# Attention in groups of four sequences, with each head's score rows on one half of the partitions

## The edit

- A group has 4 sequences instead of 2; the loops are unrolled (no loop registers), the stacks are a ring of 3 groups instead of 4.
- A head's stack rows lie on one half of the partitions (62 or 64 rows); heads 0 to 7 use the lower half, 8 to 15 the upper. The `ps_s` matmuls of a bank and the `ps_t` matmuls of a bank on the other half are issued in turn, one by one.
- 12 stack DMAs per group of 4 instead of per group of 2, each row twice as long; four DMAs of row maxima per group of 4.
- The values of two banks are written to one bank of the weighted output (`start`/`stop` across two matmuls), so the copy of the output and its transposes are made once per two sequences, half as many.
- Splitting of the maxima moves from VectorE to GpSimd; the normalised rows move from VectorE to ScalarE; the output bias becomes one TensorE matmul per group, and the residual one VectorE addition.
- VectorE adds the distance penalty in 2.5 of 4 banks on average instead of 2.

```diff
-GS = 2
+GS = 4
-RING = 4
+RING = 3
+HALF = P // 2
+HH = H // 2
-ROWS_MAX = P - 2
+ROWS_MAX = HALF - 2
...
+            def heads_of(c):
+                return (c + 2) % NB
-            return c % 2 == 1
+            def falls_on_dve(n, c):
+                return c % 2 == 1 or (c == 2 and n % 2 == 1)
...
-                            sync.dma_start(st[HD * k:HD * (k + 1), slot, :, :], parts_of[:, (r + 3) % 2, which[k], :]).then_inc(stack_dma[slot], 16)
+                        sync.dma_start(st[k::HD, slot, :, :], parts_of[:, g % 2, which[k], :]).then_inc(stack_dma[slot], 16)
...
-                nc.scalar.activation(osb[:, s, :], ps_o[:, :, :].rearrange("p b q -> p (b q)"), ACT.Identity).then_inc(o_copied, 1)
+                nc.scalar.activation(osb[:, pair, :], ps_o[:, :, :, :].rearrange("p s b q -> p (s b q)"), ACT.Identity).then_inc(o_copied, 1)
...
+            def scores_head(m, c, j, extra):
+                s, slot = m % GS, m // GS % RING
+                half, h = head(c, j)
+                rows = slice(HALF * half, HALF * half + ROWS_MAX)
+                op = pe.matmul(ps_s[:, c % 2, j * P:(j + 1) * P], qst[rows, slot, h, s * P:(s + 1) * P],
+                               kst[rows, slot, h, s * P:(s + 1) * P], start=extra is None, stop=True, skip_group_check=extra is not None)
...
                     for c in range(NB):
                         if seq_on(m):
-                            scores(pe, m, (1 + s) % 2, c, m_slot, ...)
+                            scores(m, c, extra_m)
                         if seq_on(n):
-                            scores_t(pe, n, s, c, r, i, ...)
+                            scores_t(n, c, extra_n)
+                        for j in range(HB):
+                            if seq_on(m):
+                                scores_head(m, c, j, extra_m)
+                            if seq_on(n):
+                                scores_t_head(n, c, j, extra_n)
...
+                    op = pe.matmul(ps_o[32 * j:32 * (j + 1), n % 2, c // 2, :], flat[:, first + 32 * j:first + 32 * (j + 1)],
+                                   pt[:, c, j * P:(j + 1) * P], start=c % 2 == 0, stop=c % 2 == 1, tile_position=(0, 32 * j), skip_group_check=True)
```

More of the change, by code:

```diff
@@ L18 @@
 HD = 8
-GS = 2
+GS = 4
 NG = NSEQ // GS
 GT = GS * P
-RING = 4
+RING = 3
+RING3 = 3
 HB = 4
@@ L167, in attention_stage, with part_of, group_on, own_kv @@
         o_copied, otr_done, den_ready, o_normed = sem("o_copied"), sem("otr_done"), sem("den_ready"), sem("o_normed")
[L168 to L186, removed]
-        def seq_on(n):
[L189 to L194, removed]
-            return c % 2 == 1
[L198 to L203, removed]
+        ontr_done, oT_ready, oproj_done, x_done = sem("ontr_done"), sem("oT_ready"), sem("oproj_done"), sem("x_done")
+        bo_step, bo_ready = sem("bo_step"), sem("bo_ready")
+        ahead = 3
+        late = NG - 4
+        def part_of(g):
+            return parts[g // NG]
+        def group_on(g):
+            return 0 <= g < NGALL
+        def seq_on(n):
+            return 0 <= n < NSALL
+        def own_kv(g):
+            return group_on(g) and part_of(g).get("kv_dram") is None
+        def heads_of(c):
+            return (c + 2) % NB
+        def falls_on_dve(n, c):
+            return c % 2 == 1 or (c == 2 and n % 2 == 1)
+        def fallen_by(n, c):
+            n, c = min((n, c), (NSEQ, 0)) if parts[0].get("extra") == "alibi" else (0, 0)
+            return sum(falls_on_dve(a, b) for a in range(n + 1) for b in range(NB) if (a, b) < (n, c))
+        def head(blk, j):
+            return blk // 2, 2 * j + blk % 2
         block = ctx.enter_context(nc.Block())
@@ L246, in max_rows, with stack @@
[L246 to L252, removed]
+                               x_dram[GS * g:GS * (g + 1)].rearrange("s t d -> t s d")).then_inc(in_dma[g], 16)
+            def stack(st, parts_of, which, g, first, ready):
+                slot = g % RING
+                sync.wait_ge(ready, g + 1)
+                for k in range(PAIRS):
+                    if (which[k] == 0) == first:
+                        sync.dma_start(st[k::HD, slot, :, :], parts_of[:, g % 2, which[k], :]).then_inc(stack_dma[slot], 16)
@@ new lines, in max_rows @@
+            def max_rows(g, pair):
+                sync.wait_ge(m_split, 2 * g + pair + 1)
+                for half in range(2):
+                    row = HALF * half + ROWS_MAX
+                    sync.dma_start(qst[row:row + 2, g % RING, :, 2 * pair * P:2 * (pair + 1) * P],
+                                   mpT[H * half:H * (half + 1), pair, :]).then_inc(m_dma[pair], 16)
+            for i in range(-ahead, NGALL):
+                p1, p2 = i + 3, i + 2
+                if group_on(p2):
+                    wait(sync, t_ready, (p2 - RING + 1) * GS * NB)
+                    stack(qst, qp, Q_PART, p2, True, qf_ready)
+                if group_on(i):
+                    max_rows(i, 1)
+                if group_on(p2):
+                    stack(qst, qp, Q_PART, p2, False, q_split)
+                    stack(kst, kp, K_PART, p2, True, kf_ready)
+                    stack(kst, kp, K_PART, p2, False, k_split)
+                if group_on(p1) and not own_kv(p1):
+                    wait(sync, xtr_done, p1 - 1)
+                    g1 = p1 % NG
+                    sync.dma_start(xn[:, p1 % 2, :, :], part_of(p1)["kv_dram"][g1 * GS:(g1 + 1) * GS].rearrange("s t d -> t s d")).then_inc(kv_dma[p1 % 2], 16)
+                if group_on(i + 1):
+                    max_rows(i + 1, 0)
@@ L273, in body @@
+            for i in range(-ahead, NGALL):
+                p1, p2 = i + 3, i + 2
+                if group_on(i):
+                    msplit(i, 1)
                 if group_on(p2):
                     wait(pool, k_split, p2)
[L275 to L279, removed]
+                    split(qf, qp[:, p2 % 2], qf_ready, q_split, p2, 4 * p2)
+                    pool.wait_ge(q_split, p2 + 1)
+                    split(kf, kp[:, p2 % 2], kf_ready, k_split, p2, 2 + 4 * p2)
+                if group_on(i + 1):
+                    msplit(i + 1, 0)
+                if own_kv(p1):
+                    pool.wait_ge(stats_ready, p1 + 1)
+                    wait(pool, xn_ready, GS * p1)
+                    nc.gpsimd.tensor_scalar(vareps[:, :], stat[:, :, 1], EPS, None, ALU.add).then_inc(var_ready, 1)
+                    nc.gpsimd.tensor_scalar(negmean[:, :], stat[:, :, 0], -1.0, None, ALU.mult).then_inc(negmean_ready, 1)
+                    pool.wait_ge(var_ready, p1 + 1)
+                    nc.gpsimd.tensor_tensor(rstd[:, :], vareps[:, :], const["minus_half"][:, 0:GS], ALU.pow).then_inc(rstd_ready, 1)
+                    pool.wait_ge(rstd_ready, p1 + 1)
+                    pool.wait_ge(negmean_ready, p1 + 1)
+                    nc.gpsimd.tensor_tensor(shift[:, :], negmean[:, :], rstd[:, :], ALU.mult).then_inc(shift_ready, 1)
@@ new lines, in smax, with mcopy @@
+            def smax(m, c):
+                dve.wait_ge(s_ready, m * NB + c + 1)
+                if m % 2 == 0 and c == 0:
+                    wait(dve, m_neg, m // 2 - 1)
+                at = H * (m % 2) + HB * c
+                dve.tensor_reduce(mx[:, m // 2 % 2, at:at + HB], ps_s[:, c % 2, :].rearrange("q (h k) -> q h k", h=HB),
+                                  AX.X, ALU.max).then_inc(s_max, 1)
+            def mcopy(g, pair):
+                u = 2 * g + pair
+                dve.wait_ge(mtr_done, u + 1)
+                wait(dve, m_dma[pair], g, unit=32)
+                src = (ps_q, ps_x)[pair]
+                dve.tensor_copy(mpT[:, pair, :], src[0:2 * H, 0:P].bitcast(BF16)).then_inc(m_split, 1)
@@ L327, in alibi_tables, with statistics @@
                 op.then_inc(tables_ready, 1)
-            def body(dve, i, r, lap, a):
-                p1, p2 = i + 4, i + 3
-                for s in range(GS):
-                    m = 2 * i + 3 + s
+            def statistics(g):
+                g1 = g % NG
+                if g < NG:
+                    dve.wait_ge(in_dma[g1], 16)
+                else:
+                    dve.wait_ge(x_done, g - NG + 1)
+                wait(dve, shift_ready, g)
+                for j in range(GS):
+                    dve.bn_stats(stat6[:, j, :], X[:, g1 * GS + j, :]).then_inc(stats_a, 1)
+                for j in range(GS):
+                    dve.wait_ge(stats_a, GS * g + j + 1)
+                    op = dve.bn_aggr(stat[:, j, :], stat6[:, j, :])
+                op.then_inc(stats_ready, 1)
@@ L333, in body, with residual @@
+            def residual(g):
+                dve.wait_ge(oproj_done, g + 1)
+                g1 = g % NG
+                xg = X[:, g1 * GS:(g1 + 1) * GS, :]
+                dve.tensor_tensor(xg, xg, ps_e[:, 0:GT].rearrange("t (s d) -> t s d", s=GS), ALU.add).then_inc(x_done, 1)
+            scale_bias(0)
+            for i in range(-ahead, NGALL + 1):
+                p1, p2 = i + 3, i + 2
+                for s in range(GS):
```

(176 more changed lines are left out.)

375 lines of the change are left out of this document (130 added, 245 removed).

## The computation

```python
logits = einsum('bhqd,bhkd->bhqk', q, k) / SCALE - alpha[:, None, None] * dist[None]   # layer 0, self
attn = softmax(logits, axis=-1)
out = einsum('bhqk,bhkd->bhqd', attn, v)
out = out.transpose(0, 2, 1, 3).reshape(B, T, D) @ out_w.T + out_b
...
h = _mha(x, x, x, Wq1, bq1, Wk1, bk1, Wv1, bv1, Wo1, bo1, causal=True)                  # layer 0
out = _mha(h, encoder_k, encoder_v, Wq2, bq2, Wk2, bk2, Wv2, bv2, Wo2, bo2, causal=False)
...
energy = einsum('bqhd,bkhd->bhqk', q, k) / sqrt(e)                                      # layer 1
attn = softmax(energy, axis=-1)
```

## Baseline

| what | value |
| --- | --- |
| time, median of 3 runs | 1487.01 us (1484.35 to 1491.02) |
| the profiled execution: its time, its span | 1482.47 us, 1480.6 us |
| TensorE matmul busy over the span | 1178.3 us (80%) |
| VectorE / ScalarE / GpSimd busy | 927.4 / 665.1 / 622.7 us |
| main DMA queue | 171408 packets, 83.20 MB |
| instructions | 42906 |

### Profiler output for the unedited kernel

How to read it: one execution, slowest core, us unless ns; L and a number is a source line. 1 busy time by engine, 2 the same in 40 slices (tenths; PEclk the granted TensorE clock), 3 DMA queues, 4 the chain that set the end, 5 groups by cost and what they waited for, 6 DMA issues and landing times. The chain is left out here.

```text
span 1480.6 us, 42906 instructions
## 1 busy us (share of the span) xinstructions
PE 1178.3 (80%) x12673; PEld 867.2 (59%) x12674; DVE 927.4 (63%) x2737; ACT 665.1 (45%) x1552; POOL 622.7 (42%) x724
## 2 busy tenths in 40 slices
PE   2699999999999999889952895598999424099997
PEld 1466666666666666666642785366666213088886
DVE  6578787877676666666564453577675665255554
ACT  2244444455555566556610442255556101055543
POOL 6323323323232333223127575434231247667776
PEclk9999999999999999999955898799999555599999
DMA  4644453444545555555261332545551153334443
GB/s 113 70 53 50 51 53 46 54 56 56 58 55 57 66 72 77 68 76 67 35 195 50 52 50 53 89 61 66 63 67 25 52 172 100 79 55 54 54 55 37
DMA packets 196518, 98.41 MB, mean 66 GB/s; under 512 B 26578, under 2 KB 192930, under 8 KB 196368
## 3 DMA queue, kind: packets, MB, share of 16 engines
q1 hardware_dynamic: 171408, 83.20, 37.4%
q0 software_dynamic: 19920, 11.36, 5.8%
q10 hardware_dynamic: 5040, 1.98, 0.6%
HBM read 27.84 MB, written 19.98 MB: 32 GB/s over the span
## 5 line engine op out<-in xcount | busy, mean ns | idle before, releaser
L293 DVE TENSOR_REDUCE attn_mx<-attn_ps_s 128x4 f32<-128x512 f32 x512 | 347.1, 685 | 185.8 <-PE attn_ps_s L499 181.6
L423 ACT ACTIVATE attn_pt<-attn_ps_t 128x512 f32<-128x512 f32 x512 | 306.6, 599 | 338.2 <-PE attn_ps_t L517 228.8
L499 PE MATMUL attn_ps_s<-kst,qst 126*128 126x128 bf16 x2048 | 206.6, 225 | 53.4 <-DMA kst<-attn_kp 51.0
L528 PE MATMUL attn_ps_o<-attn_pt,v 128*32 128x128 f32 x4096 | 221.9, 289 | 14.9 <-ACT attn_pt L423 12.8
L499 PEld LDWEIGHTS attn_ps_s<-kst,qst 126*128 126x128 bf16 x2048 | 150.4, 100 | 125.3 <-issue 53.4
L517 PE MATMUL attn_ps_t<-qst,kst 128*128 128x128 bf16 x2048 | 202.5, 222 | 0.0
L1037 ACT ACTIVATE ffn_hid<-ffn_ps_h,ffn_W 128x128 f32<-128x128 f32 x468 | 135.0, 369 | 148.5 <-PE ffn_ps_h L981 145.6
L270 POOL TENSOR_SCALAR attn_vareps<-attn_stat 128x2 f32<-128x2 f32 x48 | 10.6, 222 | 399.2 <-DVE attn_stat L373 399.2
L517 PEld LDWEIGHTS attn_ps_t<-qst,kst 128*128 128x128 bf16 x2048 | 147.6, 99 | 33.4 <-issue 2.1
L918 POOL DMA_INDIRECT out<-ffn_yb,ffn_xb x78 | 127.0, 1629 | 59.0 <-issue 51.5
L989 PE MATMUL ffn_ps_y<-ffn_W,ffn_hid 128*128 x936 | 132.5, 285 | 12.1 <-ACT ffn_hid L1037 4.5
(11 more groups left out here) (185 smaller groups left out, 1933.9 us busy)
## 6 DMA issues: line engine op xcount, KB each, us to landing
qst<-attn_qp SPq DMA_DIRECT2D x384, 64.0 KB
kst<-attn_kp SPq DMA_DIRECT2D x384, 64.0 KB
ffn_xb<-rows SPq DMA_DIRECT2D x117, 65.0 KB, 1.9
ffn_W<-in_F_w SPq DMA_DIRECT2D x2, 2048.0 KB, 10.0
ffn_W<-in_F_w SPq DMA_DIRECT2D x16, 256.0 KB, 5.1
X<-in_x SPq DMA_DIRECT2D x16, 128.0 KB, 3.4
qst<-attn_mpT SPq DMA_DIRECT2D x128, 8.0 KB
attn_xn<-in_ctx SPq DMA_DIRECT2D x16, 128.0 KB, 4.7
```

The costliest lines, as they stand in the source:

```text
L293: dve.tensor_reduce(mx[:, s, HB * c:HB * (c + 1)], ps_s[:, c % 2, :].rearrange("q (h k) -> q h k", h=HB), AX.X, ALU.max).then_inc(s_max, 1)
L423: nc.scalar.activation(pt[:, c, :], ps_t[:, c % 2, :], ACT.Exp).then_inc(p_ready, 1)
L499: op = pe.matmul(ps_s[:, c % 2, j * P:(j + 1) * P], qst[0:ROWS_MAX, slot, h, s * P:(s + 1) * P], kst[0:ROWS_MAX, slot, h, s * P:(s + 1) * ...
L528: op = pe.matmul(ps_o[32 * j:32 * (j + 1), c, :], v1[:, slot, s, HB * c + j, :], pt[:, c, j * P:(j + 1) * P], start=True, stop=True, tile_ ...
```

## Measured

Slower: a run takes 2.9% more time than it did.

The kernel after takes 1531.47 us (median of 4 runs, 1522.62 to 1536.65) against 1487.32 us before (1484.35 to 1491.02): 1.0289 times as long, 95% interval 1.0234 to 1.0345. The profiled execution spans 1534.7 us against 1480.6 us, and the mean granted clock of TensorE fell from 0.901 to 0.843. The second is the main DMA queue: packets, MB, and its share of the 16 DMA engines' span.

The account below looks back on a forecast made before the run. TensorE was taken to bound the attention stages; savings sum to near 100 us without overlap of the halves, near 185 us with full overlap, less 20 us for filling and draining; likeliest 125 us net, so 1360 us, 1305 to 1435.

Parts of the forecast that it names:

- the step from TensorE's work to the time: Attention stages: TensorE bounds them, busy 189.82 of 200 us (distance-penalty part), so work taken off its path shortens the time.
- half the output transposes: Attention, TensorE: half of them go; a record group lasts 0.60 us, an estimated 0.4 us saved per sequence.
- The overlap of the halves: Score matmuls on opposite partition halves may run two at a time: 0.9 us saved per sequence, or nothing if weight loads set the pace.
- the next limit: Distance-penalty part, with full overlap: VectorE's maxima, 0.685 us a bank, with penalty additions, limit near 6 us a sequence.
- The penalty moved to VectorE: Distance-penalty part: half a bank of penalty matmuls leaves TensorE for VectorE, an estimated 0.3 us saved per sequence.
- The stack DMAs: Layer 1, cross attention likewise: longer rows, half as many DMAs remove most of the waiting, 0.6 us a sequence in layer 1.
- The filling: Filling and draining with groups of 4 gives back an estimated 20 us over two stages.
- The forecast way to a slower kernel: Alternating halves expose weight loads: 4096 score matmuls take 0.1 us, not 0.055; costs 180 us against 80 gained; 1585 us; slower 0.07.
- the 125 us that the prediction took for likeliest: Whole kernel: net gain between the sums without overlap of the halves (near 100 us) and with full overlap (near 185 us).

## Afterwards

### Why the prediction was wrong

The prediction was 1360 us, the time was 1531.47 us, 1.0289 times that of the kernel before: slower, not faster.

**What failed: the step from TensorE's work to the time.** The prediction summed the work taken off TensorE, since TensorE was busy for 189.82 of 200 us at full clock, and put new waits and a lower clock at nothing, without a reason. It counted half the output transposes as a gain (0.4 us a sequence, where half a group of 0.60 us is 0.3 us) and didn't look at where the copy that feeds them had gone in ScalarE's order. That copy, on ScalarE, empties the only PSUM bank of weighted outputs. Before, it followed the exponential of a sequence's second bank and was mostly done when TensorE came to weigh into that bank again (16 waits, 12.8 us in all). The change put it behind the exponential of the third bank, which TensorE has only just made, so TensorE waits for an exponential and a copy, 0.6 us each, and at every second copy for two copies of the q projection as well. The trace of the kernel after has 62 such waits, 103.7 us. This is the main cause of the slower kernel: with these two copies alone moved one bank earlier the kernel took 1438.05 us, 0.9611 of before; and the kernel before, with only its copies moved one bank later, took 1584.54 us, 1.0622 of before. With the copies one bank earlier TensorE was also busy for 42 us less at the same 12160 instructions, with a granted clock of 0.883 instead of 0.843.

**The overlap of the halves: right, and worth less than its full size.** It was put at up to 0.9 us a sequence, 115 us for 128. The eight score matmuls start within 0.18 us, where four took 0.22 us before. With both kinds of scores on one half (and the copy one bank earlier) the kernel took 1504.83 us, 67 us more than on opposite halves. In the part with the distance penalty TensorE was busy for 22 us more (232.7 instead of 211.0 us), but the part took only 4 us more. That part did not come near the 6 us a sequence at which VectorE's work was put as the next limit: it took 9.0 us in the kernel after, and 7.9 us, as before the change, even with the copy early and the penalty divided as before. The Trainium skill says, in TensorEngine Tiling (Array Packing), under PSUM Bottleneck: "Tiling speeds up TensorE but not PSUM evacuation". The trace agrees in that part: 22 us of TensorE's time changed it by 4 us, and half a bank of VectorE's additions in PSUM by 15 us.

**The penalty moved to VectorE: of the wrong sign.** The half bank of distance penalty per sequence was booked as 0.3 us saved, 10 us in all. Dividing the penalty as before, with the copy early, took the kernel from 1438.05 to 1414.43 us; 15 us of that lie in the distance part, and TensorE's wait before the output projection fell from 15.4 to 3.4 us. The busy share of VectorE hid three additions that stand in successive banks of every second sequence.

**The stack DMAs: as expected.** The 14.0 us of waiting per 140 us of layer 1 are gone. Over the whole kernel such waits were 51.0 us before; with the copy early, 10.2 us are left at the score matmuls, for rows of maxima (some 38 us had been booked). The main queue's share of the DMA engines fell from 37.4% to 20.5%, for the same 83.20 MB in 119824 instead of 171408 packets.

**The filling: right in kind, too small.** 20 us were allowed over two stages; the first exponential comes 15.2 us later in layer 0's stage and 14.0 us later in layer 1's, 29 us. No run undid the groups of four, so what of it belongs to which step was not separated.

**The forecast way to a slower kernel did not come about:** the weight loads of alternating halves are hidden, as eight score matmuls took 0.33 us from the first start to the weighing behind them, 0.04 us each. What made the kernel slower was a wait, not matmuls.

**The sum.** Of the change's 54 us in the profiled spans, filling takes 29, the distance part 35, the causal part 2; the cross part gives 4 and layer 1's 14 (the rest, 5 us, lies between the parts and in the FFN stages). With the copy early and the penalty as before, the same change stands at 0.9501 of before, some 75 us gained, against the 125 us that the prediction took for likeliest.

### What to carry to other kernels

When a change takes work off the busiest engine, list for each of its instructions what it now waits for, in the order of the engine that releases it: one copy placed one step later on an engine that is busy for less than half the time cost 93 us here. A single buffer between two engines (here one PSUM bank) makes the place of its emptying as important as its length. And before work is moved to an engine with spare time, look at the timeline of the very banks in which it will stand, not at the share of the whole.

### What the runs showed of the hardware

Matmuls on different halves of the partitions that were issued as four and four started in turn: 1131.33, 1131.34, 1131.40 us and so on. The first of the second four started 0.17 us before the last of the first four, though the compiled program lists all of the first four ahead of it. The Trainium skill says, in TensorE: Matmul & The Clock Gate, under The mechanism (Part 3), that matmuls are "pc-monotone in start AND end", that is, in the program's order. The starts in this trace differ from that between two halves of rows, and the measurement decides. For this overlap the order of issue made no difference that could be measured (1526.36 against 1531.47 us, overlapping intervals).

The granted clock did not follow the waits alone: 157.7 us of waits of 1.25 us each left it at 0.912 over the span in the kernel before with its copies late, while 103.7 us of waits of 1.67 us each went with 0.843 in the kernel after. With the wait cut to 27.4 us the latter rose to 0.883, and putting both kinds of scores on one half left it there (0.884). Which other difference between the two kernels lowers it was not tried.
